# From the router to the attention: other engines, fewer copies and another order of the same work

## The diff under test

- x1: ScalarE applies the norm (scale and bias by partition) and all four quarters of the second scaling; VectorE only prepares the bias, and no longer scales the last quarter. The scaling of the projection weights moves ahead, into the slot stage.
- Top-2: for each of two choices a maximum over all 32 tiles at once, a comparison, a product with a falling index, a second maximum and a comparison replace the instructions by tile for maxima and their indices; the weights come from the gap of the two maxima.
- B2 is added where the experts' output leaves PSUM; the turned gates, their products with B2 and the additions to the output fall away.
- The scan loop's projections take two sets of three banks in turn; ScalarE also forms the decay.
- The roots of x2 stand after 5, 10, 15 and 20 of the scattered rows; 16 of the 64 scatters move into the attention's first 32 steps.
- q and k go to DRAM in three parts, each once (one write a group and tensor), and each pair of chunks is loaded by twelve transfers in place of four. Loads of the experts' first weights come two pairs later.

```diff
-    q_dram = nc.dram_tensor("q_parts", [NPART, DH * NH, NTOK], BF16, kind="Internal").ap()
-    k_dram = nc.dram_tensor("k_parts", [NPART, DH * NH, NTOK], BF16, kind="Internal").ap()
+
+    q_dram = nc.dram_tensor("q_parts", [3, DH * NH, NTOK], BF16, kind="Internal").ap()
+    k_dram = nc.dram_tensor("k_parts", [3, DH * NH, NTOK], BF16, kind="Internal").ap()
...
-        part2 = [[part23[i][:, j, :] for j in range(3)] for i in range(2)]
+        part2 = [[part23[i][:, 2 - j, :] for j in range(3)] for i in range(2)]
...
+        EARLY_ROWS = 48
...
+            meet(sp, 1)
+            sp.dma_start(B2R, moe_b2.partition_broadcast(P)).then_inc(ld_b2, 16)
+
             def load_pair(i):
                 if i >= RP:
                     sp.wait_ge(s_ready, 2 * NQ * (i - RP + 1))
                 if i % 2 == 0:
 
-                    sp.wait_ge(q_out[i // 2 % 2], 48 * (i // 4 + 1))
-                    sp.wait_ge(k_out[i // 2 % 2], 48 * (i // 4 + 1))
+                    sp.wait_ge(q_out[i // 2 % 2], 16 * (i // 4 + 1))
+                    sp.wait_ge(k_out[i // 2 % 2], 16 * (i // 4 + 1))
                 first = i % (NT // 2 // B) == 0
                 lo = P if first else 0
                 for a in range(2):
-                    rows = slice(64 * a, 64 * a + NPART * DH)
-                    sp.dma_start(QS[i % RP][rows, :, :], q_heads[a, :, :, i * CW:(i + 1) * CW]).then_inc(q_in[i % RP], 16)
-                    sp.dma_start(KS[i % RP][rows, :, lo:3 * P],
-                                 k_heads[a, :, :, i * CW - P + lo:(i + 1) * CW]).then_inc(k_in[i % RP], 16)
+                    for at, q0, k0, n in ((0, 0, 0, 3), (3, 0, 1, 2), (5, 0, 2, 1)):
+                        rows = slice(64 * a + DH * at, 64 * a + DH * (at + n))
+                        sp.dma_start(QS[i % RP][rows, :, :],
+                                     q_heads[a, DH * q0:DH * (q0 + n), :, i * CW:(i + 1) * CW]).then_inc(q_in[i % RP], 16)
+                        sp.dma_start(KS[i % RP][rows, :, lo:3 * P],
+                                     k_heads[a, DH * k0:DH * (k0 + n), :, i * CW - P + lo:(i + 1) * CW]).then_inc(k_in[i % RP], 16)
...
                 sp.wait_ge(q_split, g + 1)
-                for j, (a, n) in enumerate(((0, 3), (3, 2), (5, 1))):
-                    sp.dma_start(q_dram[a:a + n, :, span].rearrange("n r t -> r n t"),
-                                 part3[g % 2][:, j:j + 1, :].broadcast_to([P, n, GW])).then_inc(q_out[g % 2], 16)
+                sp.dma_start(q_dram[:, :, span].rearrange("n r t -> r n t"), part3[g % 2]).then_inc(q_out[g % 2], 16)
                 sp.wait_ge(k_split, g + 1)
-                for a, n in ((0, 3), (3, 2), (5, 1)):
-                    sp.dma_start(k_dram[a:a + n, :, span].rearrange("n r t -> r n t"),
-                                 part23[g % 2][:, 0:n, :]).then_inc(k_out[g % 2], 16)
+                sp.dma_start(k_dram[:, :, span].rearrange("n r t -> r n t"), part23[g % 2]).then_inc(k_out[g % 2], 16)
...
-                if 4 <= i < 4 + E:
-                    e = i - 4
+                if 6 <= i < 6 + E:
+                    e = i - 6
...
-            X2_ROOTS = (6, 11, 17, 23)
-            for t in range(NT):
-                for j in range(TOP):
-                    pool.indirect_dma_start(xs_dram, bass.IndirectOffsetOnAxis(ap=PJI[:, t, j:j + 1], axis=0),
-                                            XL[:, t, :], None).then_inc(xs_ready, 16)
-                if t in X2_ROOTS:
-                    root("x2", X2_ROOTS.index(t))
+            def sort_row(n):
+                pool.indirect_dma_start(xs_dram, bass.IndirectOffsetOnAxis(ap=PJI[:, n // TOP, n % TOP:n % TOP + 1], axis=0),
+                                        XL[:, n // TOP, :], None).then_inc(xs_ready, 16)
+
+            for q in range(4):
+                for n in range(5 * q, 5 * q + 5):
+                    sort_row(n)
+                root("x2", q)
+            for n in range(20, EARLY_ROWS):
+                sort_row(n)
...
+                if i % 2 == 1 and EARLY_ROWS + i // 2 < NT * TOP:
+                    sort_row(EARLY_ROWS + i // 2)
...
-            def gates_turn(i):
-                if i == 0:
-                    pe.wait_ge(gt_ready, 1)
-                if i >= 1:
-                    pe.wait_ge(gTs_ready, i)
-                transposes(bank[7], GT[:, i * TG:(i + 1) * TG, :], n=E).then_inc(gT_ready, 1)
-
-            def gates_bias(i):
-
-                pe.wait_ge(gTs_ready, i + 1)
-                if i == 0:
-                    pe.wait_ge(pos_ready, 1)
-                if i >= 2:
-                    pe.wait_ge(gb_used, i - 1)
-                for t in range(TG):
-                    last = mm(bank4[i % 2][:, t, :], gTt[i % 2][:, t * P:(t + 1) * P], B2E[:, :], start=True, stop=True)
-                last.then_inc(gb_ready, 1)
...
             pe.wait_ge(col_ready, 5)
             for g in range(NG + 2):
                 if g < NG:
-                    if g >= 1:
-                        pe.wait_ge(gate_ready, g)
+                    if g == 1:
+                        pe.wait_ge(pos_ready, 1)
+                    if g >= 2:
+                        pe.wait_ge(gate_ready, g - 1)
                     for j, w in enumerate(("Wg", "Wv", "Wd")):
-                        last = mm(bank[3 + j], m2[w], XRT[:, g * GW:(g + 1) * GW], start=True, stop=True)
+                        last = mm(bank[GVD[g % 2] + j], m2[w], XRT[:, g * GW:(g + 1) * GW], start=True, stop=True)
                     last.then_inc(gvd_ready, 1)
...
                 if g == 0:
                     row_counts()
-                if 1 <= g <= NG:
-                    gates_turn(g - 1)
-                if g >= 2:
-                    gates_bias(g - 2)
...
-            for g in range(NG + 1):
-                if g < NG - QT // TG:
-                    if g * TG % QT == 0:
-                        act.wait_ge(rstd_ready, root_no("x1n", g * TG // QT))
-                        act.wait_ge(xn_quarter, 4 + g * TG // QT + 1)
-                    for t in range(g * TG, (g + 1) * TG):
-                        last = A(XR[:, t, :], XN[:, t, 0:C], ACT.Identity, bias=zero_col, scale=RS2[:, t:t + 1])
-                    last.then_inc(xr_ready, 1)
-                if g >= 1:
-                    i = g - 1
-                    act.wait_ge(xrT_ready, i + 1)
-                    nc.scalar.copy(XRT[:, i * GW:(i + 1) * GW], bank[7]).then_inc(xrT_copied, 1)
+            def turned_x1(i):
+                act.wait_ge(xrT_ready, i + 1)
+                nc.scalar.copy(XRT[:, i * GW:(i + 1) * GW], bank[7]).then_inc(xrT_copied, 1)
+
+            for q in range(4):
+                act.wait_ge(nb_ready, q + 1)
+                for t in range(q * QT, (q + 1) * QT):
+                    last = A(XN[:, t, 0:C], ACC[:, t, :], ACT.Identity, bias=NB[:, t:t + 1], scale=RS1[:, t:t + 1])
+                last.then_inc(xn_quarter, 1)
+                if q >= 1:
+                    turned_x1(2 * q - 2)
+                act.wait_ge(rs2_ready, q + 1)
+                act.wait_ge(xn_quarter, 4 + q + 1)
+                for t in range(q * QT, (q + 1) * QT):
+                    last = A(XR[:, t, :], XN[:, t, 0:C], ACT.Identity, bias=zero_col, scale=RS2[:, t:t + 1])
+                    if t % TG == TG - 1:
+                        last.then_inc(xr_ready, 1)
+                if q >= 1:
+                    turned_x1(2 * q - 1)
+            turned_x1(NG - 2)
+            turned_x1(NG - 1)
...
-            act.wait_ge(gates_ready, 1)
-            A(LE[:, :, :], LE[:, :, :], ACT.Exp).then_inc(gates_ready, 1)
             for g in range(NG + 1):
                 if g < NG:
+                    o = GVD[g % 2]
                     act.wait_ge(gvd_ready, g + 1)
                     if g >= 2:
                         act.wait_ge(scan_ready, g - 1)
-                    A(tg_t[g % 2], bank[3], ACT.Tanh, scale=0.5, bias=cst[:, 0:1])
-                    A(tv_t[g % 2], bank[4], ACT.Tanh, bias=co["bv"])
-                    A(ta_t[g % 2], bank[5], ACT.Tanh, scale=0.5, bias=cst[:, 1:2]).then_inc(gate_ready, 1)
-                if g >= 1:
-                    i = g - 1
-                    act.wait_ge(gT_ready, i + 1)
-                    if i >= 2:
-                        act.wait_ge(gb_ready, i - 1)
-                    nc.scalar.copy(gTt[i % 2], bank[7][0:E, :]).then_inc(gTs_ready, 1)
+                    A(ta_t[g % 2], bank[o + 2], ACT.Tanh, scale=0.5, bias=cst[:, 1:2]).then_inc(decay_ready, 1)
+                    A(tg_t[g % 2], bank[o], ACT.Tanh, scale=0.5, bias=cst[:, 0:1])
+                    A(tv_t[g % 2], bank[o + 1], ACT.Tanh, bias=co["bv"]).then_inc(gate_ready, 1)
+                    act.wait_ge(decay_ready, g + 1)
+                    A(ta_t[g % 2], ta_t[g % 2], ACT.Identity, bias=cst[:, 13:14], scale=0.499).then_inc(decay_used, 1)
+                if g == 0:
+                    act.wait_ge(gap_ready, 1)
+                    A(G12[:, 1, :], G12[:, 1, :], ACT.Exp).then_inc(gap_exp, 1)
...
```

(153 more changed lines are left out.)

5 lines of the change are left out of this document (removed).

## The computation

```python
xn = _layernorm(x)
x = x + L0_attn(xn) + L0_ffn(xn)              # layer 0: time mixing, slots
xn = _layernorm(x)                            # "x1" in the kernel
# min_gru on rmsnorm(xn): three projections, a gate, a scan over time
g, v, d = linear(n, Wg, bg), linear(n, Wv, bv), linear(n, Wd, bd)
a, x_scan = 0.001 + 0.998 * sigmoid(d), sigmoid(g) * tanh(v)
h = associative_scan(a, x_scan)               # h_t = a_t * h_(t-1) + x_scan_t
x2 = xn + h
x3 = x2 + sliding_attn(rmsnorm(x2))           # 16 heads of 8, window 128
x4 = x3 + glu_ffn(rmsnorm(x3))
# mixture of 8 experts on xn, two a token
logits = _ln(xn, ls, lb) @ router_w.T + router_b
topw, topi = top_k(softmax(logits), 2);  topw = topw / sum(topw)
y_e = gelu(_ln(xn, ls_e, lb_e) @ W1_e.T + B1_e) @ W2_e.T + B2_e
out = x + x4 + sum over the two experts of topw * y_e
```

## Where the time went without the edit

| stretch (us) | what runs | PE | DVE | ACT | POOL | PE clock | DMA share |
|---|---|---|---|---|---|---|---|
| 140 to 171 | x1 norm, three quarters | 22.77 | 26.31 | 10.62 | 19.08 | 0.50 | 0.00 |
| 171 to 186 | last quarter, router logits | 11.41 | 12.87 | 3.19 | 7.98 | 0.50 | 0.00 |
| 186 to 202 | top-2, row positions | 11.53 | 15.05 | 4.43 | 1.18 | 0.89 | 0.00 |
| 202 to 252 | scan loop | 40.65 | 38.63 | 17.66 | 38.23 | 0.75 | 0.14 |
| 252 to 304 | q/k/v, splits, writes | 33.40 | 30.96 | 27.06 | 32.96 | 0.80 | 0.85 |
| 304 to 340 | attention, first steps | 33.24 | 29.90 | 34.02 | 25.61 | 0.88 | 0.92 |
| 340 to 550 | attention | 196.12 | 175.71 | 190.26 | 153.52 | 0.99 | 0.30 |
| 550 to 656 | feed-forward | 97.90 | 56.62 | 41.45 | 15.23 | 0.98 | 0.06 |
| 656 to 800 | experts | 136.69 | 64.11 | 63.69 | 69.05 | 0.99 | 0.24 |

### Profiler output for the unedited kernel

One profiled execution on the slowest core, in us unless ns is written; L12 is line 12 of the kernel. 1 busy time (PEld: TensorE's weight loads), 2 busy tenths in 40 slices (PEclk: granted clock), 3 DMA queues, 4 the chain that ended last, 5 costly groups with the idle time before them and its releaser, 6 DMA issues.

```text
span 823.9 us, 17175 instructions
## 1 busy us (share of the span) xinstructions
PE 672.7 (82%) x5506; PEld 470.8 (57%) x5506; DVE 575.4 (70%) x1686; ACT 438.4 (53%) x1172; POOL 419.1 (51%) x385
## 2 busy tenths in 40 slices
PE   1588667686987649999988999997999899999950
PEld 1345456573554425565655665663665699998950
DVE  6989963989685668888888778765555444444428
ACT  2533212233345639998988998984433244444420
POOL 4783100662777727777767777665000044544530
PEclk9789985558877959999999999999999999999985
DMA  8133000000113999543532520002000022222229
GB/s 275 36 108 107 17 1 0 0 1 10 40 50 122 340 282 223 111 76 67 108 62 57 91 51 2 2 4 102 1 1 0 14 61 75 67 74 64 69 82 271
DMA packets 83046, 64.34 MB, mean 78 GB/s; under 512 B 5912, under 2 KB 79136, under 8 KB 82720
## 3 DMA queue, kind: packets, MB, share of 16 engines
q1 hardware_dynamic: 78560, 54.46, 26.1%
q0 software_dynamic: 4416, 8.99, 3.3%
HBM read 34.30 MB, written 29.12 MB: 77 GB/s over the span
## 4 chain that ended last, share of the span: by engine, by line
PE 41%; DVE 32%; issue 10%; ACT 7%; DMA 5%; POOL 3%; SPq 3%; ACTq 0%; DVEq 0%; POOLq 0%
PE PS L951 6%; DVE PS L1607 6%; PE PS L943 6%; PE PS L922 3%; ACT SM L1115 3%; PE PS L885 3%; DVE NM L1609 3%; PE PS L886 3%; PE PS L814 2%; PE PS L622 2%; PE PS L824 2%; DVE ACC L1712 2%; PE PS L578 2%; PE PS L862 2%; DMA k_parts<-R 2%
## 5 line engine op out<-in xcount | busy, mean ns | idle before, releaser
L1115 ACT ACTIVATE SM<-PS,NM 128x128 f32<-128x128 f32 x512 | 157.0, 386 | 24.9 <-DVE NM L1609 23.7
L569 POOL DMA_INDIRECT y_by_choice<-BIG,DSTI x72 | 69.1, 959 | 153.6 <-DVE BIG L1706 140.8
L550 POOL TENSOR_TENSOR SM<-SM,M 128x512 f32<-128x512 f32 x86 | 109.9, 1278 | 49.1 <-ACT SM L1123 38.7
L1181 ACT ACTIVATE BIG<-PS,B1C 128x256 f32<-128x256 f32 x144 | 63.7, 474 | 79.6 <-PE PS L943 79.6
L1607 DVE COPY_PREDICATED PS<-M,PS 128x512 f32<-128x512 uint32 x120 | 82.7, 689 | 31.2 <-PE PS L814 31.1
L1609 DVE TENSOR_REDUCE NM<-PS 128x4 f32<-128x512 f32 x128 | 88.5, 691 | 4.4
L824 PE MATMUL PS<-M,SM 128*128 128x128 f32 x512 | 86.2, 292 | 0.0
L459 POOL TENSOR_TENSOR RS<-VE,MH 128x8 f32<-128x8 f32 (+1 forms) x25 | 41.4, 1658 | 88.1 <-DVE VE L1219 74.7
L529 POOL DMA_INDIRECT x_sorted<-BIG,PJI x64 | 65.0, 1016 | 40.5 <-DVE PJI L1540 21.8
L1123 ACT COPY SM<-PS 128x512 f32<-128x512 f32 x128 | 78.9, 616 | 2.0 <-PE PS L824 1.8
L951 PE MATMUL PS<-BIG 128*128 128x128 f32 x576 | 71.0, 276 | 1.4 <-DVE BIG L1706 1.4
(11 more groups left out here) (302 smaller groups left out, 1378.1 us busy)
## 6 DMA issues: line engine op xcount, KB each, us to landing
BIG<-k_parts SPq DMA_DIRECT2D x28, 288.0 KB, 6.1
BIG<-q_parts SPq DMA_DIRECT2D x32, 192.0 KB, 4.7
x_sorted<-SM SPq DMA_DIRECT2D x7, 715.0 KB, 5.3
BIG<-x_sorted SPq DMA_DIRECT2D x37, 130.0 KB
BIG<-y_by_choice SPq DMA_DIRECT2D x16, 256.0 KB, 4.4
q_parts<-SM SPq DMA_DIRECT2D x8, 384.0 KB, 4.3
k_parts<-R SPq DMA_DIRECT2D x8, 384.0 KB, 4.1
ACC<-in_x SPq DMA_DIRECT2D x4, 512.0 KB, 6.2
```

Of the source, the lines that this page charges most:

```text
L550: nc.gpsimd.tensor_tensor(PC4[i % R3], PT4[i % R3], m2["maskcur"].unsqueeze(1).broadcast_to([P, HQ, P]), ALU.mult).then_inc(pc_ready, 1)
L569: pool.indirect_dma_start(y_dram, bass.IndirectOffsetOnAxis(ap=DSTI[:, t:t + 1], axis=0), YB[t], None).then_inc(y_sent[t], 16)
L1115: last = A(P4[i % R3][:, h, :], PSQ[i % 2][:, h, P:2 * P], ACT.Exp, bias=NM[:, i % 2, h:h + 1])
L1181: A(HE[:, f, :], bank[f][:, 0:BW], ACT.Gelu, bias=B1C[:, e * NF + f:e * NF + f + 1]).then_inc(act_ready, 1)
```

## Measured

The changed kernel takes 816.39 us, the median of nine runs (811.78 to 822.65), against 826.4 us before (nine runs too, 823.85 to 827.89): a ratio of 0.99 with a 95% interval of 0.9868 to 0.9932. Forecast were 810.5 us and a range of 802 to 819 us, so 10.0 of the 15 us came. The profiled execution of the changed kernel took 815.29 us, its span is 813.5 us, mean granted clock 0.889.

The account below looks back on a forecast made before the run. Between 140 and 302 us a chain of waits, no full engine, was taken to bound the kernel; experts stay bound by TensorE. Terms 2 - 1.5 - 10.5 - 7 + 2 = -15 us gave 810.5 us, range 802 to 819 us.

Parts of the forecast that it names:

- The q/k/v stage: Stage that took 50 us: the bytes written halve, so writes of parts fall back to their latency; 7 us less.
- The loads: Twelve loads a pair instead of four should hide behind the attention; no time charged.
- x1 and the router: Before the first scan: logits as before or 2 us later; dropping gate products gives back about 1.5 us.
- The scan loop: First scan to first turn of x2: VectorE's 4 us a group remains, about 37 us in all, 10 to 11 us less.
- The attention: 16 scatters of 1.02 us enter GpSimd's attention work, which takes 1.4 of 1.93 us a step; 2 us charged.
- The rival that was named: Attention: each scatter holds the chain 1.02 us plus 0.3 us issue gap, 21 us, about 830 us; chance of slower 0.04.
- the rest: Outside the changed stages: the experts stay bound by TensorE; no term in the sum.

## Looking back

### Why the prediction had the direction and two thirds of the size

**The main cause is the writes of q and k.** Each group's three bf16 parts of q and of k went to DRAM as six copies, by three transfers each, and ScalarE waited 15.6 us for copies to land before it could fill a part buffer again. Written once, by one transfer each, the wait is 1.9 us and the q/k/v stage takes 42.7 in place of 51.0 us. With the old transfers (writes and loads) put back and all else changed, the kernel took 823.34 us, a ratio to before of 1.0003 (0.9965 to 1.0042); with the new transfers alone in the old kernel, 818.33 us, a ratio of 0.9912 (0.988 to 0.9943), against 0.99 (0.9868 to 0.9932) for the whole change. So this one part carries the gain that could be measured.

**The q/k/v stage: the size right, the reason only in part.** The forecast took 7 us; the trace shows 8.2 us. Its reason was that the bytes written halve, so that only latency is left. The bytes did halve, the DMA engines' mean busy share from the first turn of x2 to the first score fell from 0.83 to 0.64, and the median landing of a 384 KB write of k from 4.1 to 3.4 us. But the number of writes fell too, from six to two a group, and SyncE issues them one after another. On the chain of the kernel before, between 251.13 and 302.09 us, SyncE's issuing stands with 13.9 us beside 13.6 us of landing (start, length, what):

```profile
284.33 0.76 SPq L409
285.13 2.11 SPq L409
287.29 0.50 SPq L409
287.84 0.48 SPq L405
288.36 0.54 SPq L405
288.94 0.50 SPq L405
289.48 1.08 SPq L409
290.61 0.91 SPq L409
291.56 5.21 DMA k_parts<-R
```

In the changed kernel the issuing of writes has 0.4 us on the chain and their landing 4.9 us. How much of the gain is bytes and how much the number of transfers, no run separates. The Trainium skill, page "DMA: Bandwidth & Descriptors", section "Anatomy of one DMA — SWDGE (gpsimd) path", gives about 2.0 us plus the bytes over 436 GB/s for one transfer that GpSimd issues; an estimate by it is 2.9 us for 384 KB, and the 3.4 us of these transfers, issued by SyncE, are 0.5 us above it.

**The loads: hidden, but for the first pair.** The forecast put nothing for twelve loads a pair of chunks in place of four. In the attention's first 40 steps that held: with the late scatters left out they took 72.7 us, as before. Ahead of the first score it did not: SyncE issued the first pair's twelve loads one after another from 275.05 us on, the last one landed at 285.09 us, and the first score started at 285.23 us after a wait of 7.0 us for it. Before, TensorE waited 7.3 us at that place, for VectorE.

```profile
PE PS L801 <- DMA BIG<-k_parts: 7.0, 1, 7.0
```

**x1 and the router: a term of the wrong sign.** The forecast counted 64 activations of 0.48 us on ScalarE, 36 us in a row with the copies, and so logits up to 2 us late and a first scan 0.5 us later. Eight activations took 3.19 us, 0.40 us each: the mean length in the row includes an overlap with the next one, and busy time over count of the same row (9.8 us for 24) had said 0.41. The first scan came 2.7 us earlier, and 3.6 us earlier counted from the first addition of the stage, which this execution reached 0.9 us late: 1.7 us up to the logits and 1.9 us, where 1.5 us were forecast, from there to the scan.

**The scan loop: mis-sized.** Forecast were 10 to 11 us less from the first scan to the first turn of x2, with two bank sets letting TensorE run ahead. Measured were 5.9 us. The step that failed is the bank sets: the second set lies on the banks of the row counts, so the second group's projections waited 6.0 us for the row positions, a wait that the forecast did not price. With the row counts moved to other banks and nothing else changed, the loop took 37.0 us, the forecast's own figure, in place of 42.5 us, and the kernel 811.44 us. With one set of three banks for all groups, which has no such wait, it took 40.6 us, less than with the two sets as built, and the kernel took 814.3 us. In these traces two sets are thus worth 3.6 us once nobody else holds their banks.

**The attention: mis-sized by a factor of two.** The forecast charged 2 us for 16 scatters among GpSimd's masks, since GpSimd had 0.5 us free in each step. It cost 4.0 us: the first 40 steps took 76.7 us with the scatters and 72.7 us without them, in the kernel before and with the 16 left out of the changed one. Mean room in a step does not help a mask whose turn comes while a scatter of 1.0 us runs. The rival that was named, each scatter holding the chain for its full length and 21 us in all, was far off: about a quarter of each scatter reached the chain.

**The total was helped by luck.** In the profiles x1 and the router came out 3.2 us and the q/k/v stage 1.2 us better than forecast, the scan loop 4.6 us and the attention 3.6 us worse (a part of it a stretch at the lower clock, 6.8 us long, which lasts 3.4 us in a second profile), and the rest, put at nothing, 0.9 us worse. The misses cancel in part and leave 4.6 us; with the bad ones alone the sum would have given some 819.6 us, past the range of 802 to 819 us.

**What stays open.** By the traces, everything besides the transfers brings the first turn of x2 forward by 8.6 us (9.5 us counted from the first addition of the x1 stage) and costs 4.0 us in the attention, so 4 to 6 us should be left. Timed, it left 1 to 3 us, which the intervals do not tell from nothing: 823.34 against 824.37 us with the old transfers, 815.31 against 818.33 us with the new ones. In the profiled execution of the kernel with the old transfers put back, another 4.6 us went in the last 88 steps of the attention (177.6 against 173.0 us), at a mean clock of 0.96 against 0.99. Executions of one kernel differ by up to 11 us. The profiles with the slower attention are those with longer or more stretches at a clock of 0.50, and the kernel before has one too; how many come in executions without a profile, and whether the change brings them more often, no run shows.

### What to carry to other kernels

Where a double buffer waits for stores to land, count the bytes stored and the transfers that one engine has to issue for them: copies that the reader can make for itself belong on the reading side (here more and smaller loads, hidden behind other work but for the first ones). A second buffer set is worth only what its first use leaves: ask for each new buffer who holds it before. Work moved into another engine's slack is priced by how long one piece of it holds the next hand-over, not by the mean slack; and a change of many parts is best judged by one part alone and by all but that part.

### What the runs showed of the hardware

- TensorE stood 6.0 us before 198.67 us in the changed kernel, and from 193.0 to 203.2 us its granted clock was 0.50, the lower level of 1.2 GHz; with that wait taken away it was 1.00 in the same stretch. The weight loads of the projections' matmuls of 512 columns, one for each, came every 0.85 us until 203.1 us and every 0.43 us from 203.6 us on: here an idle wait cost its length and a slower restart. Rows by stretch (length; busy time of TensorE, its weight loads, VectorE, ScalarE and GpSimd; clock, DMA share, GB/s), the changed kernel and the one with the row counts in other banks:

```profile
193.00:203.20 10.20, 4.53 (x6) 1.96 (x7) 7.69 (x28) 0.00 (x0) 3.04 (x3) 0.50 0.04 13
```

```profile
193.00:203.20 10.20, 6.81 (x20) 2.82 (x18) 9.56 (x24) 4.90 (x8) 3.73 (x3) 1.00 0.04 13
```

- The clock also fell to 0.50 within the attention, in the middle of its steps: for 6.8 us from 378.4 us in the profile of the kernel with the old transfers, after 6.4 us with TensorE busy for 5.05 us at a clock of 1.00. The longest idle time of TensorE ahead of it, from 372 us on, was 1.31 us, a wait for ScalarE. In the kernel before, the clock fell at 510.5 us after 6.4 us with 5.10 us busy and one wait of 1.3 us; waits for ScalarE on that line occur 28 times in its attention. Why it falls at those places, no run shows.
- Eight scalings of 128x128 kept VectorE busy for 8.3 us before the change, while GpSimd multiplied 128x1024 tiles beside them (four in 7.46 us), against 2.19 us for eight similar ones of the first norm, when GpSimd had only small roots. The longest of the eight took 1.95 us. On ScalarE the same eight took 3.21 us beside one of those products and 3.19 us beside the roots. The Trainium skill, page "GPSIMD Engine Reference", section "Specifications", says that GpSimd's SBUF interfaces are shared with VectorE, with contention where a VectorE instruction runs in a 2-port perf mode or has two SBUF inputs. The trace agrees in that VectorE was held up and ScalarE was not; in which mode the scalings ran, no run shows.
